# Rope of a projected tile emitted three projection groups after it instead of four

**Profile.** The page is one execution under the profiler, slowest core; times in us unless marked ns, Lnnn a source line. Parts: engine busy times, 40 slices in busy tenths (PEclk is TensorE's granted clock), DMA queues, the critical chain, the costliest instruction groups (busy, mean ns, idle before and its releaser), DMA issues.

```text
span 3594.4 us, 39144 instructions; the slowest of 8 cores (3587.0 to 3594.4 us)
## 1 busy us (share of the span) xinstructions
PE 3305.1 (92%) x15536; PEld 1559.8 (43%) x15536; DVE 755.2 (21%) x1526; ACT 387.7 (11%) x709; POOL 397.6 (11%) x365
## 2 busy tenths in 40 slices
PE   3677965599999999999999999999999999999998
PEld 2543423344444444444444444444444444444443
DVE  3433543311020110201202112021121211201102
ACT  3421422301000000000000000000000000000000
POOL 0000100001101111011110110101101011011110
PEclk9578986599999999999999999999999999999999
DMA  4143641037868567587675766757758576676664
GB/s 155 36 52 34 66 48 24 1 47 71 89 91 82 63 84 71 77 82 75 80 75 72 82 67 86 76 70 84 68 81 81 68 80 65 92 73 75 80 63 126
DMA packets 678657, 259.68 MB, mean 72 GB/s; under 512 B 596688, under 2 KB 674896, under 8 KB 675408
## 3 DMA queue, kind: packets, MB, share of 16 engines
q0 software_dynamic: 674448, 231.83, 58.7%
q1 hardware_dynamic: 2880, 16.98, 1.4%
q10 hardware_dynamic: 1152, 8.39, 0.7%
HBM read 480.58 MB, written 8.39 MB: 136 GB/s over the span
## 4 chain that ended last, share of the span: by engine, by line
PE 90%; DVE 3%; issue 2%; ACT 2%; DMA 2%; DVEq 0%; ACTq 0%; SPq 0%; POOLq 0%
PE ps L831 25%; PE ps L883 25%; PE ps L845 25%; PE ps L446 4%; PE ps L731 3%; PE ps L473 2%; PE ps L522 2%; PE ps L357 1%; PE ps L667 1%; PE ps L394 0%; PE pt L694 0%; DVE STAT L302 0%; PE ps L670 0%; DMA WA<-wkT 0%; ACT A L683 0%
## 5 line engine op out<-in xcount | busy, mean ns | idle before, releaser
L831 PE MATMUL ps<-XN,WA 128*128 128x512 bf16 x4224 | 957.2, 380 | 1.2 <-DMA WA<-wg 1.2
L845 PE MATMUL ps<-XN,WA 128*128 128x512 bf16 x4224 | 954.8, 379 | 0.0
L883 PE MATMUL ps<-U,A 128*128 128x512 bf16 x4224 | 913.6, 379 | 11.3 <-DVE A L860 11.3
L883 PEld LDWEIGHTS ps<-U,A 128*128 128x128 bf16 x4224 | 412.5, 98 | 512.4 <-issue 16.9
L831 PEld LDWEIGHTS ps<-XN,WA 128*128 128x128 bf16 x4224 | 413.8, 98 | 501.4 <-issue 4.6
L845 PEld LDWEIGHTS ps<-XN,WA 128*128 128x128 bf16 x4224 | 413.3, 98 | 498.4
L860 DVE TENSOR_TENSOR A<-GS,ps 128x512 bf16<-128x512 f32 x264 | 181.7, 688 | 1645.4 <-PE ps L845 1645.4
L856 ACT ACTIVATE GS<-ps 128x512 f32<-128x512 f32 x264 | 157.9, 598 | 2505.7 <-PE ps L831 2505.7
L901 DVE SCALAR_TENSOR_TENSOR OA<-ps,CMB,OA 128x512 f32<-128x512 f32 x256 | 180.4, 747 | 441.9 <-PE ps L883 441.9
L278 POOL DMA_DIRECT2D WA<-wg x88 | 100.5, 1142 | 854.4 <-PE ps L831 817.9
L446 PE MATMUL ps<-XN,WA 128*128 128x512 bf16 x640 | 147.6, 386 | 1.8 <-DMA WA<-wqT 1.3
(11 more groups left out here) (115 smaller groups left out, 1179.7 us busy)
## 6 DMA issues: line engine op xcount, KB each, us to landing
WA<-wg POOLq DMA_DIRECT2D x88, 512.0 KB, 6.7
WA<-wu POOLq DMA_DIRECT2D x88, 512.0 KB, 6.4
U<-wd POOLq DMA_DIRECT2D x32, 1408.0 KB, 10.5
WA<-swg POOLq DMA_DIRECT2D x44, 512.0 KB, 7.4
WA<-swu POOLq DMA_DIRECT2D x44, 512.0 KB, 7.9
U<-swd POOLq DMA_DIRECT2D x16, 1408.0 KB, 10.5
WA<-x_prefix ACTq DMA_DIRECT2D x8, 1024.0 KB, 5.9
OA<-x_main SPq DMA_DIRECT2D x8, 1024.0 KB, 20.6
```

The costliest lines, as they stand in the source:

```text
L831: ins = e.matmul(PS[bg][:, :], WA[:, gbase + ic * 128: gbase + (ic + 1) * 128], XN[:, ic * NT + tt * 512: ic * NT + tt * 512 + 512], start ...
L845: ins = e.matmul(PS[bu][:, :], WA[:, ubase + ic * 128: ubase + (ic + 1) * 128], XN[:, ic * NT + tt * 512: ic * NT + tt * 512 + 512], start ...
L883: ins = e.matmul(PS[pair[kk]][:, :], A1[:, i * NT + ct * 128: i * NT + ct * 128 + 128], UB[:, dbase + i * 512: dbase + (i + 1) * 512], sta ...
```

**Timings so far.**

| what | value |
|---|---|
| timed runs, us | 3854.47 and 3633.35, median 3743.91 |
| profiled execution, us | 3595.91 |
| its span in the trace (slowest core), us | 3594.4 |
| TensorE busy | 3305.1 us, 92% |
| VectorE, ScalarE, GpSimd busy | 21%, 11%, 11% |
| projection matmuls of Q and K of the main tokens (L446) | 640, 147.6 us |
| rope matmuls (L394), all three projections | 48, 20.1 us |
| TensorE idle before rope matmuls, wait on VectorE's last rope operation | 21.6 us (Q), 30.9 us (K) |

**Task.**

```python
xn = _layernorm(x)
q = (xn @ Wq.T)   # 16 heads of 128
k = (xn @ Wk.T)   # 4 heads of 128
v = (xn @ Wv.T)
q = q * cos + _rotate_half(q) * sin
k = k * cos + _rotate_half(k) * sin
qf = elu(q) + 1.0
kf = elu(k) + 1.0
# causal linear attention: state += kf v^T, z += kf, out = (qf state) / (qf z)
attn = out @ Wo.T
# 8 experts, top 2, and a shared expert of width 5632
x = x + attn + ffn(xn)
```

**Change tried.** A tile's rope is emitted once more than three tiles are in the list, instead of more than four.

```diff
                 pend.append((oc, tt, bank, 4 + k_idx % 2, dslice))
-                if len(pend) > 4:
+                if len(pend) > 3:
                     emit_rope(*pend.pop(0))
         while pend:
             emit_rope(*pend.pop(0))
```

**Outcome.** New time over old: 0.9961, so close to no change.

The changed kernel takes 3584.95 us in the median of 36 runs, the kernel before 3599.82 us in 35. The ratio is 0.9961 (95% interval 0.9952 to 0.9971): 0.39% faster, some 14 us. The profiled executions took 3584.18 and 3595.91 us, 11.7 us apart. Of the kernel before, 18 of the 35 runs lie between 3595.7 and 3599.8 us, and of the changed one 28 of 36 between 3583.0 and 3587.1 us; the others, the 3633 and 3854 us among them, are longer by a disturbance that hits both kernels, and the ratio leaves out what it clearly disturbed. The medians of those 18 and 28 runs, 3596.4 and 3584.7 us, are 11.7 us apart as well; the 14 us lie a little high.

A forecast was written before the change was run, and what follows sets the result against it. TensorE was taken to bound the three projections; 3.05 + 3 + 3.4, about 9.5 us off 3594.4, gave some 3586 us profiled. Because two timed runs scattered higher, 3620 us was predicted, range 3575 to 3740 us.

The forecast's parts named there:

- The sum: Three projections on TensorE: 3.05 us (K), 3 us (prefix K) and 3.4 us (Q) less, about 9.5 us or 0.26%.
- a removed leftover step: Behind the projection loops: one leftover rotation fewer removes 4.15 us for K and 3.75 us for Q.
- what comes back in the loop: Inside the loops: one more step carries a rotation, adding 1.1 us for K and some 0.4 us for Q.
- The price of the loop step without a rotation: K loop: 3.61 us of projection, subtracted from the 4.71 us of a step with a rotation.
- only the matmul was counted, 0.4 us: Q loop: of the 3.75 us removed, some 0.4 us returns as the rotation's matmul, leaving 3.4 us less.
- the last, from the sum to the time: Whole kernel: profiled execution some 3586 us, but 3620 us predicted because timed runs of 3633 and 3854 us scatter widely.
- No new wait inside the loops: Projection loops: rope chains keep their distance of one projection group each, so no new wait was expected.
- The way to the other side: Behind the three leftover stretches: clock returns later, 32 us each at half clock, some 16 us each, about 3635 us.
- a clock that gains: Q's leftover rotations: clock fell to 0.51 there; a shorter stretch may save a little more, under 3 us.

**Why the prediction was right in its sum and wrong in its time.**

**The main cause.** Behind each of the three projection loops TensorE runs the rotations (rope's matmuls) still held in the list, with nothing between them, and waits for the chain of VectorE and ScalarE operations of the tile before: K's rotations 3.56 us or more each in the main tokens and some 4 us in the prefix, Q's in pairs, 4 to 6.7 us. The change leaves three rotations there instead of four. The fourth runs inside the loop, where 16 projection matmuls cover most of the chain. That took 3.25, 3.83 and 3.85 us off the prefix K, Q and K projections, 10.9 us in all, and everything behind starts earlier by as much. On core 7 the idle time of TensorE before rotations fell by 8.9 us, from 60.6 to 51.7. With the leftovers put between the matmuls of the following stage instead, 46 us went and the change was worth only 2.2 us; with one leftover more the three projections took 9.1 us longer, with one fewer than in the changed kernel 9.3 us less.

**The sum was right.** It took a removed leftover step (4.15 us for K, 3.75 us for Q) less what comes back in the loop, 9.5 us. Measured were 10.9 us in these stages, 11.7 us between the profiled executions and some 14 us by the ratio. Two of its terms were off a little. The price of the loop step without a rotation was read as 3.61 us, the time of one group with the end of its last matmul; but what follows a group starts 3.45 us after it (451.81 to 455.26 before), so K's step adds 1.26 us and not 1.1. And for Q only the matmul was counted, 0.4 us, while every second rotation of Q in the loop also waits 0.61 us for VectorE: two steps with a rotation take 8.10 us (443.49 to 451.59), which makes 0.6 us each. With these, and the prefix by its own rows (4.58 us for a leftover, 1.59 us in the loop), the sum is 9.0 us. With the distance taken from five groups to four, and from three to two, 9.1 and 9.3 us were measured. The step of the change itself, from four to three, is some 1.7 us above these. Of that, 0.35 us is the wait of K's first leftover (3.91 us before, 3.56 us after, on every core). The waits for weights from DMA in the three projections fell by 1.0 us (2.2 to 1.2 us, medians of the eight cores), and by 0.5 and 0.7 us in the steps beside it. The rest is open.

**The predicted time was wrong.** The step that failed is the last, from the sum to the time. The two timed runs before, 3633 and 3854 us, were taken as scatter in which the kernel would go on living, and 3620 us was named, although the sum gave 3586 us. That number lies above the 3599.82 us that the kernel before measured, so taken as a forecast it says 20 us slower, against its own reasoning; the kernel became faster by 11.7 us (profiled executions), to a median of 3584.95 us. The time lay in the range of 3575 to 3740 us and within 2%, but the upper 100 us of that range came from those two runs, while 18 of 35 runs of the kernel before lie within 4 us of the 3595.91 us of the profiled execution. That execution, whose cores all show a granted clock of 0.943 to 0.949 and spans within 8 us, was the better anchor: with the 9.5 us taken off, it gives the measured median within 2 us.

**No new wait inside the loops: right, but for 0.3 us.** The forecast expected that rope chains inside the loops would make no new wait. The rotation of K in the loop waits 0.88 us for ScalarE's copy before and after, every second one of Q 0.61 us for VectorE. In the prefix the rotation that moved into the loop waited 1.51 us, against 1.21 us for its neighbours.

**The way to the other side, a clock that comes back later, didn't come about; nor does the clock show a gain.** The forecast's counter case put 16 us of half clock behind each of the three stretches, for 3635 us, and its sum allowed up to 3 us for a clock that gains. Before the change the granted clock on core 7 was 1.00 up to 462 us, 0.50 from 464 to 478 us, where Q's leftovers ran and K's first matmuls began (474.62), and 1.00 again from 480 us. The first 64 matmuls of the K projection follow directly on Q's leftovers. On core 7 they took 16.35 us before and 15.62 us after, on core 3 16.35 and 16.61 us:

```profile
469.53 16.35 PE L446 MATMUL ps<-XN,WA 128*128 128x512 bf16 x64
```

```profile
462.94 16.61 PE L446 MATMUL ps<-XN,WA 128*128 128x512 bf16 x64
```

They got shorter by 0.7 us on cores 0 and 7 and longer by 0.3 to 1.0 us on cores 1, 3, 5 and 6 (the traces of cores 2 and 4 lack some of these matmuls). All matmuls of the projections and of V together are busy for 236.6 us before and 236.5 us after, in the median of the eight cores. So one leftover fewer moved the clock's share by nothing that shows. Windows of these 17 us on core 7 (stretch, length, busy us of TensorE, its weight loads, VectorE, ScalarE, GpSimd, granted clock, DMA share, GB/s), before and after; it is one of the two cores that gained:

```profile
474.60:491.60 17.00, 16.47 (x66) 6.95 (x65) 1.87 (x6) 3.52 (x6) 1.15 (x1) 0.86 0.32 32
```

```profile
465.90:482.90 17.00, 16.00 (x66) 6.66 (x64) 2.29 (x7) 3.65 (x7) 1.86 (x2) 0.90 0.32 32
```

Taking the leftovers away altogether did move it. With the leftovers put between the matmuls of the following stage and the distance at three, both V projections of core 7 ran at a granted clock of 1.00: their matmuls take 379 ns each instead of 396 and 394, which makes 28.3 us instead of 29.6 and 29.5. The Trainium skill says of this clock (TensorE: Matmul & The Clock Gate, section What's actually happening) that the low rate is the default and activity releases it; the trace agrees, with the clock at 0.50, the lower of its levels (1.2 of 2.4 GHz), where TensorE stood between rotations, and at 1.00 again behind them.

**What to carry to other kernels.**

Where a loop holds work back by some steps to hide its latency, what is left behind the loop runs with next to nothing hidden. Find that stretch in the timeline (the same wait, once for each item left), and count it for each call of the loop. A shorter distance saves one item as long as the loop's waits don't grow; handing the items on to the stage that follows saves nearly all of them, and leaves the distance almost without price. Before a small gain or loss is put down to the clock, look at every core: here two cores said one thing and four the other. And take the base for a predicted time from the profiled execution, where all cores agree, rather than from two timed runs that disagree by 221 us.

**What the runs showed of the hardware.**

The leftovers have a price beyond their own stretch, which the forecast touched only as a possible gain of up to 3 us: TensorE's clock falls during them, and the matmuls behind start at the lower level. In the kernel before, the 64 matmuls behind Q's leftovers took 16.35 us on core 7. Four groups of 16 at 3.45 us, as inside the loop, would be 13.8 us, so by this estimate the low clock costs 2.5 us there. That price is paid once for each stretch, whether two or five leftovers stand in it: with distances of two to five groups the matmuls of the projections and of V are busy for 236.5 to 237.3 us in the median of the eight cores, and for 232.7 us with the leftovers carried into the next stage at distance three. Carrying them took 39.0 us of idle time before rotations away on core 7 of the 60.6, but the profiled execution got shorter by 46.1 us. Part of the rest is matmul time, on core 7: the V projections lost 2.5 us (59.1 to 56.6) and the rotations 2.0 us (20.1 to 18.1), with not one matmul less. On core 3 of that kernel the clock still fell in the prefix, to 0.94 over the 30 us around its V projection.
